# Graph layer on one core: three lists summed inside transposes, and a table signalled in parts

**Profile.** One profiled execution on the slowest core, in us unless ns is written; L12 is line 12 of the kernel. 1 busy time (PEld: TensorE's weight loads), 2 busy tenths in 40 slices (PEclk: granted clock), 3 DMA queues, 4 the chain that ended last, 5 costly groups with the idle time before them and its releaser, 6 DMA issues.

```text
span 685.3 us, 15446 instructions
## 1 busy us (share of the span) xinstructions
PE 596.7 (87%) x3744; PEld 488.8 (71%) x3744; DVE 645.1 (94%) x2644; ACT 563.0 (82%) x1534; POOL 486.4 (71%) x518
## 2 busy tenths in 40 slices
PE   3000178999999999999999999999999999999997
PEld 2000167888788888888888888888888888888886
DVE  6993769999999999999999999999999999999994
ACT  2100077999999999999999999999999999999995
POOL 6185577777777777777777777777777777777740
PEclk9999999999999999999999999999999999999999
DMA  7013125666566666666666666666656666666652
GB/s 219 31 26 98 26 73 141 171 165 163 172 175 176 167 166 167 174 175 178 174 167 165 168 173 178 175 177 171 164 160 178 175 178 175 167 170 167 169 149 88
DMA packets 89068, 105.41 MB, mean 154 GB/s; under 512 B 13046, under 2 KB 80630, under 8 KB 89050
## 3 DMA queue, kind: packets, MB, share of 16 engines
q1 hardware_dynamic: 72630, 79.11, 37.0%
q0 software_dynamic: 16000, 24.90, 18.3%
q10 hardware_dynamic: 420, 1.21, 0.5%
HBM read 64.35 MB, written 40.81 MB: 153 GB/s over the span
## 4 chain that ended last, share of the span: by engine, by line
PE 72%; POOL 12%; DVE 7%; issue 4%; DMA 3%; SPq 0%; ACT 0%; POOLq 0%; DVEq 0%; ACTq 0%
PE ps L1086 21%; PE ps L1062 14%; POOL x_far L509 12%; PE ps L1075 10%; PE ps L1068 10%; PE ps L1073 7%; PE ps L1069 6%; PE ps L1076 4%; DVE key L622 2%; DVE found L617 2%; DMA e_src<-in_src_dram 1%; DMA wpairs<-packed,start_i 1%; DMA x_far<-in_x_dram,src_table 1%; DMA packed<-pairs,rank_i 0%; POOL wpairs L496 0%
## 5 line engine op out<-in xcount | busy, mean ns | idle before, releaser
L509 POOL DMA_INDIRECT x_far<-in_x_dram,src_table x462 | 448.5, 971 | 147.3 <-issue 140.5
L992 ACT ACTIVATE h<-x_in,ln 128x96 f32<-128x96 f32 x792 | 309.1, 455 | 0.0
L1086 PE MATMUL ps<-Waug,zT 97*128 97x97 f32 x1584 | 213.7, 271 | 0.0
L1086 PEld LDWEIGHTS ps<-Waug,zT 97*128 97x128 f32 x1584 | 210.2, 192 | 2.6
L986 ACT ACTIVATE h<-x_far,ln 128x96 f32<-128x96 f32 x462 | 192.0, 457 | 17.7 <-DVE ln L799 17.7
L774 DVE TENSOR_SCALAR hit<-node,far_n 128x360 f32<-128x360 f32 (+3 forms) x462 | 190.9, 437 | 0.0
L829 DVE SCALAR_TENSOR_TENSOR y<-ps,recip,x_in 128x96 f32<-128x96 f32 x792 | 188.8, 303 | 0.2
L1062 PE MATMUL ps<-ident,h 128*97 128x128 f32 x792 | 143.4, 290 | 13.1 <-ACT h L992 13.1
L1062 PEld LDWEIGHTS ps<-ident,h 128*97 128x97 f32 x792 | 95.1, 164 | 23.1 <-ACT h L992 13.6
L966 ACT ACTIVATE zT<-ps 97x384 f32<-97x384 f32 x198 | 94.3, 476 | 21.0 <-PE ps L1069 17.9
L568 DVE BATCH_NORM_STATS2 stats<-x_in 128x6 f32<-128x192 f32 x396 | 110.1, 343 | 0.0
(11 more groups left out here) (124 smaller groups left out, 325.4 us busy)
## 6 DMA issues: line engine op xcount, KB each, us to landing
x_in<-in_x_dram SPq DMA_DIRECT2D x132, 288.0 KB, 3.3
out_dram<-y SPq DMA_DIRECT2D x132, 288.0 KB
x_far<-in_x_dram,src_table POOLq DMA_INDIRECT x462
packed<-zeros ACTq DMA_DIRECT2D x3, 394.7 KB
e_dst<-in_dst_dram SPq DMA_DIRECT2D x1, 525.0 KB, 4.9
e_src<-in_src_dram SPq DMA_DIRECT2D x1, 525.0 KB, 5.7
packed<-pairs,rank_i POOLq DMA_INDIRECT x12, 3.2
wpairs<-packed,start_i POOLq DMA_INDIRECT x6, 4.4
```

The costliest lines, as they stand in the source:

```text
L509: pool.indirect_dma_start(out=x_far[:, r, t, :], out_offset=None, in_=x, in_offset=bass.IndirectOffsetOnAxis(ap=src_table[:, s, t:t + 1], ...
L992: done = act.activation(h[:, r, k, 0:D], x_in[:, r, w, t * D:t * D + D], ACT.Relu, bias=L[:, 2, k:k + 1], scale=L[:, 1, k:k + 1])
L1086: last = pe.matmul(ps[:, 4 + w, t * A:(t + 1) * A], zT[:, w, t * P:(t + 1) * P], Waug[:, :], start=True, stop=True)
```

**Old kernel.**

| what | value |
|---|---|
| time, median of 3 (lowest to highest) | 686.87 us (686.41 to 690.16) |
| the profiled execution: its time, its span | 687.01 us, 685.3 us |
| busy: TensorE / VectorE / ScalarE / GpSimd | 596.7 / 645.1 / 563.0 / 486.4 us |
| chain that ended last: TensorE, GpSimd, VectorE, issue, DMA | 72%, 12%, 7%, 4%, 3% |
| x_far gathers on GpSimd (x462) | 971 ns each in the mean; 140.5 us of issue before them in all |
| busy from 162 to 198 us (36 us): TensorE, VectorE | 34.72, 34.55 us |
| busy from 198 to 234 us (36 us): TensorE, VectorE | 36.00, 36.00 us |

**Task.**

```python
# x: 100000 x 96 f32; src, dst: 150000 edges, sorted by dst; one edge of each node is its own loop
h = maximum(layernorm(x, eps=1e-5), 0)
msg = h[src] @ W + b
out = x + segment_sum(msg, dst) / clip(degree(dst), 1)[:, None]
```

**Modification.** TensorE reads the three lists as they were loaded and sums them in PSUM, by three accumulating transposes for each part of the table; VectorE no longer adds them. The sources' half of a block's table is written and signalled first (`src_ready`), then the targets' half, with the windows' bases subtracted on the way out of PSUM. The tests read six sums (`brink`) of their own. Step 0's own rows are normalized, and its `hit` matrices made, between the tables and the arrival of its gathers. VectorE, ScalarE and TensorE load the flag after the first three steps, where they did so before the first. The diff, cut to its core:

```diff
...
-            pool.wait_ge(table_ready, 1)
             for s in range(STEPS):
                 r = s % RING
-                if s == 1:
-                    pool.wait_ge(table_ready, BLOCKS)
+                if s % BLOCK_STEPS == 0:
...
-            own_statistics(0, 0)
-
-
+            own_statistics(0, 0).then_inc(own_stats_ready, 1)
+
+            dve.wait_ge(own_std_ready, 1)
+            dve.reciprocal(ln[:, 0, 1, 0:GT], ln[:, 0, 0, 0:GT]).then_inc(own_inverse_ready, 1)
+            dve.wait_ge(own_inverse_ready, 1)
+            dve.scalar_tensor_tensor(out=ln[:, 0, 2, 0:GT], in0=stats[:, 0, 0:GT, 1], scalar=-1.0, in1=ln[:, 0, 1, 0:GT],
...
+            dve.wait_ge(c_pool, 12)
+            for a in range(PAIRS_STEP):
+                link(dve.memset(node3[(1 - a) * HALF:(2 - a) * HALF, a], NOWHERE))
...
+            for g in range(BLOCKS):
+                steps = slice(g * BLOCK_STEPS, (g + 1) * BLOCK_STEPS)
+                bases = base_row[:, g * TABLE_ROWS:(g + 1) * TABLE_ROWS]
...
+                dve.wait_ge(turned, 2 * g + 1)
+                link(dve.tensor_scalar(src_table[:, steps, 0:SHARED].rearrange("p s (w t) -> p t s w", t=FULL),
+                                       turned_full(0), 0.0, float(N - 1), ALU.max, ALU.min))
+                for w in range(PAIRS_STEP):
+                    link(dve.tensor_scalar(src_table[w * HALF:(w + 1) * HALF, steps, SHARED], turned_half(0, w),
+                                           0.0, float(N - 1), ALU.max, ALU.min))
+                settle()
+                dve.sem_inc(src_ready, 1)
+                dve.wait_ge(turned, 2 * g + 2)
+                link(dve.tensor_tensor(tgt_table[:, steps, 0:SHARED].rearrange("p s (w t) -> p t s w", t=FULL),
+                                       turned_full(1),
+                                       bases.rearrange("p (o s w) -> p o s w", o=1, w=PAIRS_STEP)
+                                       .to_broadcast([P, FULL, BLOCK_STEPS, PAIRS_STEP]), ALU.subtract))
...
+            settle()
...
+            targets(0, 0)
+            for w in range(GROUP):
+                hits(0, 0, w)
...
             for g in range(BLOCKS):
                 dve.wait_ge(wpairs_loaded[g], 16 * SPREAD)
-                link(dve.tensor_tensor(wpairs[:, g, 0], wpairs[:, g, 0], wpairs[:, g, 1], ALU.add))
-                settle()
-                link(dve.tensor_tensor(wpairs[:, g, 0], wpairs[:, g, 0], wpairs[:, g, 2], ALU.add))
-                settle()
-                got = wpairs[:, g, 0].rearrange("p (c k) -> p k c", k=2)
-                link(dve.tensor_scalar(wedge[:, g, 0, :], got[:, 0, :], 0.0, float(N - 1), ALU.max, ALU.min))
-                link(dve.tensor_scalar(wedge[:, g, 1, :], got[:, 1, :], base[:, g:g + 1], None, ALU.subtract))
-                settle()
-                dve.sem_inc(wedge_ready, 1)
-
+                for rank_nos, k in ranks:
+                    link(dve.tensor_tensor(brink[:, g, k], listed(g, 0, rank_nos), listed(g, 1, rank_nos), ALU.add))
...
+            settle()
+            for g in range(BLOCKS):
+                for rank_nos, k in ranks:
+                    link(dve.tensor_tensor(brink[:, g, k], brink[:, g, k], listed(g, 2, rank_nos), ALU.add))
+            settle()
+            for g in range(BLOCKS):
+                link(dve.tensor_scalar(brink[:, g, :], brink[:, g, :], base[:, g:g + 1], None, ALU.subtract))
+            settle()
...
                 tested = faults[0:TABLE_ROWS, 3 + TESTS * g:3 + TESTS * (g + 1)]
 
...
+                for k, (rank_no, limit) in enumerate(upper):
+                    link(dve.scalar_tensor_tensor(out=tested[:, k:k + 1], in0=brink[:, g, k:k + 1], scalar=float(limit),
+                                                  in1=wtest[:, g, k:k + 1], op0=ALU.is_ge, op1=ALU.add))
...
-                dve.wait_ge(turned, TURNS * (g + 1))
-                for kind, table in enumerate((src_table, tgt_table)):
-                    part = table[:, g * BLOCK_STEPS:(g + 1) * BLOCK_STEPS, :]
-                    for t in range(FULL):
-                        link(dve.tensor_copy(
-                            part[:, :, 0:SHARED].rearrange("p s (w t) -> p s w t", t=FULL)[:, :, :, t],
-                            ps[:, 4 + kind, t * TABLE_ROWS:(t + 1) * TABLE_ROWS].rearrange(
-                                "p (s w) -> p s w", w=PAIRS_STEP)))
-                    for w in range(PAIRS_STEP):
-                        link(dve.tensor_copy(
-                            part[w * HALF:(w + 1) * HALF, :, SHARED],
-                            ps[w * HALF:(w + 1) * HALF, 4 + kind, (FULL + w) * TABLE_ROWS:(FULL + w + 1) * TABLE_ROWS]
-                            .rearrange("p (s w) -> p s w", w=PAIRS_STEP)[:, :, w]))
-                settle()
-                dve.sem_inc(table_ready, 1)
+            settle()
...
-            broken = edges_broken(dve)
-            dve.wait_ge(c_pool, 11)
-            for a in range(PAIRS_STEP):
-                link(dve.memset(node3[(1 - a) * HALF:(2 - a) * HALF, a], NOWHERE))
-            settle()
...
-            dve.wait_ge(table_ready, BLOCKS)
-            targets(0, 0)
             far_statistics(0, 0).then_inc(stats_ready, 1)
-            for w in range(GROUP - 1):
-                hits(0, 0, w)
-            early_hits(0, GROUP - 1)
-            late_hits(0, GROUP - 1)
-            inverse(0, 0)
-            shift(0, 0)
+            dve.wait_ge(std_ready, 1)
+            dve.reciprocal(ln[:, 0, 1, GT:], ln[:, 0, 0, GT:]).then_inc(ln_chain, 1)
+            dve.wait_ge(ln_chain, 1)
+            dve.scalar_tensor_tensor(out=ln[:, 0, 2, GT:], in0=stats[:, 0, GT:LN, 1], scalar=-1.0, in1=ln[:, 0, 1, GT:],
+                                     op0=ALU.mult, op1=ALU.mult).then_inc(ln_ready, 1)
...
+            broken = iterations(dve, body, lambda: edges_broken(dve))
...
-            broken = edges_broken(act)
-            deviation(0, 0)
+            act.wait_ge(own_stats_ready, 1)
+            act.activation(ln[:, 0, 0, 0:GT], stats[:, 0, 0:GT, 2], ACT.Sqrt, bias=eps[:, :],
+                           scale=1.0 / D).then_inc(own_std_ready, 1)
+            act.wait_ge(own_ln_ready, 1)
+            for k in range(GT):
+                act.activation(h[:, 0, k, 0:D], x_in[:, 0, k // TILES, k % TILES * D:k % TILES * D + D], ACT.Relu,
+                               bias=ln[:, 0, 2, k:k + 1], scale=ln[:, 0, 1, k:k + 1])
+            act.wait_ge(stats_ready, 1)
+            act.activation(ln[:, 0, 0, GT:], stats[:, 0, GT:LN, 2], ACT.Sqrt, bias=eps[:, :],
+                           scale=1.0 / D).then_inc(std_ready, 1)
...
+                            done = act.activation(h[:, r, k, 0:D], x_far[:, r, slot, :], ACT.Relu,
+                                                  bias=L[:, 2, k:k + 1], scale=L[:, 1, k:k + 1])
...
+                        for t in range(TILES if r > 0 or not first else 0):
                             k = w * TILES + t
                             done = act.activation(h[:, r, k, 0:D], x_in[:, r, w, t * D:t * D + D], ACT.Relu,
                                                   bias=L[:, 2, k:k + 1], scale=L[:, 1, k:k + 1])
...
+            broken = iterations(act, body, lambda: edges_broken(act))
...
             for g in range(BLOCKS):
-                pe.wait_ge(wedge_ready, g + 1)
-                if g > 0:
-                    pe.wait_ge(table_ready, g)
+                pe.wait_ge(wpairs_loaded[g], 16 * SPREAD)
                 for kind in range(2):
-                    for t in range(FULL):
-                        pe.transpose(ps[:, 4 + kind, t * TABLE_ROWS:(t + 1) * TABLE_ROWS],
-                                     wedge[:, g, kind, t * P:(t + 1) * P],
-                                     ident[0:TABLE_ROWS, 0:TABLE_ROWS]).then_inc(turned, 1)
-
-                    pe.transpose(ps[0:HALF, 4 + kind, FULL * TABLE_ROWS:(FULL + 1) * TABLE_ROWS],
-                                 wedge[:, g, kind, FULL * P:PACKED],
-                                 ident[0:TABLE_ROWS, 0:TABLE_ROWS]).then_inc(turned, 1)
-                    pe.transpose(ps[:, 4 + kind, (FULL + 1) * TABLE_ROWS:(FULL + 2) * TABLE_ROWS],
-                                 wedge[:, g, kind, PACKED - P:PACKED],
-                                 ident[0:TABLE_ROWS, 0:TABLE_ROWS]).then_inc(turned, 1)
+                    bank = 4 + 2 * g + kind
+                    for t, (slots, first) in enumerate(((P, 0), (P, P), (P, 2 * P), (HALF, FULL * P), (P, PACKED - P))):
+                        for i in range(SPREAD):
+                            got = wpairs[:, g, i, :].rearrange("p (c k) -> p k c", k=2)[:, kind, first:first + slots]
+                            last = pe.matmul(ps[0:slots, bank, t * TABLE_ROWS:(t + 1) * TABLE_ROWS], got,
+                                             ident[0:TABLE_ROWS, 0:TABLE_ROWS], start=(t == 0 and i == 0),
+                                             stop=(t == FULL + 1 and i == SPREAD - 1), is_transpose=True)
```

(159 more changed lines are left out.)

1 line of the change is left out of this document (removed).

**Effect.** Run time went down by 0.8%.

With the change the kernel takes 682.14 us (median of 6, 681.23 to 684.60) where the kernel before took 687.85 us (median of 6, 686.41 to 690.16). The ratio is 0.992, with an interval of 0.9905 to 0.994: 4.1 to 6.5 us less. The profiled execution took 681.66 us, its span is 679.9 us, 5.4 us less than before.

A forecast was written before the change was run, and what follows sets the result against it. The prediction took one chain before step 0, from the lists' windows to the first gather, as the bound, with the gathers' pace reaching the end. 686.9 less 3.6 for the earlier first gather gives 683.3 us, range 681.2 to 685.8.

The forecast's parts named there:

- The way to the first gather: Before step 0: without VectorE's adds and clips, with fifteen transposes and sources alone, first gather near 69.1 us, 3.6 us earlier.
- The stretched gather: Step 0's first gather may lose its stretch, 1.76 us where the mean is 0.971; counted only a little.
- Step 0's early work: Step 0's own rows and comparisons made early let TensorE start sooner, but step 1 waits for its gathers; counted as nothing.
- The gain arrives at the end: Gathers follow one another about 1.27 us apart without a wait, so an earlier first gather reaches the end undiminished.
- TensorE's wait at step 11: At 187.46 us TensorE waits for a gather issued at 181.22 us, read as the gathers' pace still reaching TensorE.
- The flag's load "should vanish": The load, about 1.02 us on VectorE, moves behind step 2; most of it should vanish in idle time around step 11.
- the wait around step 11: TensorE and VectorE have some 1.3 us of idle time around step 11, to take up most of the flag's load.

**Why the prediction was right, and which term was too small.**

The main cause is the start of the gathers of step 0, from which all 462 gathers follow without a pause. With the change the first gather starts at 68.89 us, where it started at 72.75, and the second at 70.16 us, where it started at 74.81; the span is 5.4 us shorter, the time 4.1 to 6.5. When the whole change was kept and idle work on GpSimd alone put the first gather back to 72.40 us, the kernel took 687.13 us, between 0.3% less than the kernel before and no difference, where the whole change took 682.14. In four of seven traces VectorE waits over 1 us for a gather at most once between step 2 and the last step (a late wait), and in these the span behind the second gather is 609.7 to 610.5 us, whatever lay ahead of it.

The forecast time, 683.3 us, lies 1.2 us above the measured 682.14; the forecast gain, 3.6 us, is less than the 4.1 to 6.5 measured. That the time came out closer than the gain is luck: the sum started from 686.9 us, the median of three executions, and 27 later executions of the kernel before have a median of 687.89.

**The way to the first gather.** The prediction let it start near 69.1 us, and it started at 68.89. Fifteen transposes took 2.0 us (forecast 1.9), and the sources' table with its signal 1.1 us (forecast 1.1). Of the 3.86 us, 0.55 looks like chance: the lists were read that much earlier (58.67 and 58.12 us), in a spread of 58.04 to 59.86 over the traces. From the list's read to the first gather it is 14.08 us before and 10.77 after, 3.31 us less. With VectorE adding the lists again it was 11.72, so the sums on TensorE are worth 0.95 us; with the sources signalled only together with the targets it was 12.31, so the early signal is worth 1.54. The remaining 0.8 us fits the clip and the subtraction, which stood between sum and transposes and now take place on the way out of PSUM; this share is argued and was not run by itself.

**The stretched gather was the term that was too small.** The first gather took 1.76 us before, beside VectorE's additions for the second block, and the prediction counted "only a little" for losing this. All of the excess went: the first gather takes 0.97 us, which is why the second one gains 4.65 and not 3.86. With VectorE's additions back, the gather beside the second block's addition took 1.26 us. The rest of the span's 5.4 us comes later: from the second gather's start to the end of the last it is 587.0 us before and 585.6 after, 1.4 less, and from there to the span's end 23.5 and 24.2, 0.7 more. Of the 1.4, 0.6 falls to the gathers of steps 0 to 4, which were stretched less (in steps 1 and 2 the longest took 1.53 us before and 1.13 after); 0.8 falls to the loop, where the execution before met a late wait and the one after did not, and isn't shown to belong to the change.

**Step 0's early work counts as nothing: the traces agree, the times alone don't settle it.** This is the part of the change that normalizes step 0's own rows and makes its 0/1 matrices while its gathers fly. The loop's step 1 still waits 3.24 us for its gathers, step 2 2.83. Of two kernels with the flag loaded ahead of step 0, the one with the early work took 65.98 us from the first list's read to VectorE's preparation of step 5, the one without it 65.94. And with the early work in place but the first gather put back to 72.40 us, the kernel took 0.8 us less than the kernel before, no more than its second gather's 1.1 us. The time of the kernel with the early work taken back and the flag at its old place, 684.47 us or 1.1 to 5.9 us less than before, would also allow a loss of some 2 us; its profiled execution met three late waits, and so did the one with the late first gather.

**The gain arrives at the end: right, but the sign for it was a wrong one.** The prediction held that the gathers follow one another without a wait and that their pace reaches the end. In none of the seven traces does GpSimd stand idle for more than 0.31 us between two gathers, so an earlier or later first gather moves the last one with it. The prediction read this from TensorE's wait at step 11, which is not the regular pace: VectorE's 1.45 us wait behind it is one of the late waits that come in some executions, and the kernel after has none there. That VectorE and TensorE are busy without a gap from 126 to 650 us doesn't make them the ones that set the pace; VectorE has done a step in 8.52 us, where it mostly takes the gathers' 8.88.

**The flag's load "should vanish": half right.** Behind step 2 ScalarE's load of the flag leaves it idle for 1.11 us, TensorE then waits 0.72 us for its rows, VectorE 0.46 us for TensorE, and one step takes 9.53 us, 0.65 more than the others. It was not VectorE's own load that cost this, there was no idle time left in that step to take it, and the wait around step 11 that was to take it is missing. Most of it came back in another way: VectorE made up 0.55 us in three steps from 239.71 to 265.80 us. With the loads ahead of step 0 the long step is gone and the ratio to the kernel before is the same 0.992, from four executions; a difference of under 1 us is not excluded.

**What to carry to other kernels.**

When the gathers of a loop follow one another without a pause from the first to the last, a startup in front of it gives its saving about one to one, but only on the chain that starts the first of them: find the wait that steps 1 and 2 still meet and shorten what starts it, here one half of a table. Work that is made ready for step 0 beside it brings little or nothing as long as step 1 waits for the same source. Where several engines are busy without a gap, see whether an instruction takes longer in some steps than in others before you call one of them the limit. When a wait stands alone in the middle of a trace, look whether a second trace has it before a sum is rested on it.

**What the runs showed of the hardware that was not expected.**

VectorE and GpSimd run in step with 8.88 us each, and each is slowed beside the other. In the usual step one gather of seven takes 1.05 us, one 0.97 and the others 0.94; VectorE's seven comparisons (`hit`) take 3.06 to 3.09 us together, the one of 480 columns 0.64. In the step of 8.52 us from 248.52 us on the comparisons took 2.75 us, this one 0.47, but a gather took 1.26 (timeline of the kernel after):

```profile
246.22 0.64 DVE L748 TENSOR_SCALAR hit<-node,far_n 128x480 f32<-128x480 f32 x1
...
253.35 1.26 POOL L516 DMA_INDIRECT x_far<-in_x_dram,src_table  x1 [0.30 <-issue]
...
254.90 0.47 DVE L748 TENSOR_SCALAR hit<-node,far_n 128x480 f32<-128x480 f32 x1
```

Seven gathers of 0.94 us with 0.30 us of issue each would take some 8.7 us (an estimate from these rows), VectorE's step has been 8.52: both are less than the 8.88 that they take together. No run tried either alone.

A few times in some executions a late gather holds VectorE for 1.3 to 1.6 us: four times in an execution of 687.65 us, whose kernel also took 680.99 us, and never between step 2 and the last in one of 681.66 us. Each comes with one step of 10.2 to 10.4 us, and in eleven of twelve cases a step of about 8.5 us stands two steps ahead of it, so it costs about 1 us (8.52, 8.77 and 10.31 less three times 8.88 is 0.96). The traces show how it comes about. In the steady steps VectorE copies a step's targets 0.72 us after the step's last gather has ended. Two short steps bring it some 0.53 us ahead of that end, in all twelve cases, and it has to wait until the gather has landed; then it is back at 0.72. In two traces, the whole change and the one with VectorE's additions put back, the distance was 1.97 us from step 6 on. There the same short steps, at 240 and at 520 us, only brought it down to 0.72, and these two met no late wait at all. In five of the seven traces the first late wait behind 120 us comes at 155 to 185 us. What sets the short steps off was not tried, nor what makes the distance 0.72 or 1.97. Only one execution of each kernel was traced; in the one of 687.65 us the four waits would make some 4 of the 6.7 us by which it differs from the shortest (an estimate from the 0.96).
